# First-layer swiglu experts: the low parts of the weights on VectorE, the high parts of weights and rows on ScalarE

**Trace summary.** How to read it: one execution, slowest core, us unless ns; L and a number is a source line. 1 busy time by engine, 2 the same in 40 slices (tenths; PEclk the granted TensorE clock), 3 DMA queues, 4 the chain that set the end, 5 groups by cost and what they waited for, 6 DMA issues and landing times. The chain is left out here.

```text
span 3677.2 us, 45117 instructions
## 1 busy us (share of the span) xinstructions
PE 3026.3 (82%) x14970; PEld 1727.0 (47%) x14971; DVE 2416.0 (66%) x3826; ACT 1327.0 (36%) x1575; POOL 871.3 (24%) x530
## 2 busy tenths in 40 slices
PE   7814888845998997699889899897899999999986
PEld 4502677745998996122223223221444444444443
DVE  4567677535666665667667677683677777776773
ACT  2200121121444442055545455455244444443331
POOL 1200566503445442110110110100211121121210
PEclk9955899956999998599999999999899999999998
DMA  3100333351222222423313303300100111011011
GB/s 119 69 30 6 75 88 88 49 195 41 64 58 61 71 34 54 74 29 59 59 14 59 69 5 60 56 8 23 39 30 10 44 44 44 10 56 55 6 44 58
DMA packets 121862, 189.35 MB, mean 51 GB/s; under 512 B 35453, under 2 KB 85650, under 8 KB 115280
## 3 DMA queue, kind: packets, MB, share of 16 engines
q1 hardware_dynamic: 94960, 152.80, 16.1%
q0 software_dynamic: 26752, 34.64, 5.8%
HBM read 124.65 MB, written 61.08 MB: 51 GB/s over the span
## 5 line engine op out<-in xcount | busy, mean ns | idle before, releaser
L2015 DVE TENSOR_REDUCE main_neg_max_half<-main_test 128x1 f32<-128x512 f32 x1024 | 652.2, 685 | 236.1 <-PE main_test L1838 222.4
L1945 ACT ACTIVATE main_probs<-main_score 128x1024 f32<-128x1024 f32 x512 | 501.2, 1022 | 436.1 <-PE main_score L1853 435.6
L1838 PE MATMUL main_test<-main_k_stack,main_q_stack 96*128 96x512 bf16 x1024 | 386.4, 409 | 114.1 <-DVE main_neg_max_half L2015 72.0
L2544 ACT ACTIVATE packed_probs<-packed_score 128x1024 f32<-128x1024 f32 x256 | 262.4, 1025 | 400.2 <-PE packed_score L2424 397.1
L2663 DVE TENSOR_REDUCE packed_neg_max_half<-packed_test 128x1 f32<-128x512 f32 x512 | 333.2, 685 | 96.9 <-PE packed_test L2405 92.8
L1838 PEld LDWEIGHTS main_test<-main_k_stack,main_q_stack 96*128 96x128 bf16 x1024 | 85.9, 98 | 520.6 <-DVE main_neg_max_half L2015 464.6
L1853 PE MATMUL main_score<-main_q_stack,main_k_stack 98*128 98x512 bf16 x1024 | 312.6, 389 | 19.8 <-ACT main_mod L1929 6.0
L1865 PE MATMUL main_acc<-main_probs,main_v 128*32 128x512 f32 x2048 | 278.6, 614 | 6.4 <-DVE main_context L2007 4.3
L2436 PE MATMUL packed_acc<-packed_probs,packed_v 128*64 128x512 f32 x1024 | 266.1, 628 | 0.0
L2405 PE MATMUL packed_test<-packed_k_a,packed_q_a 128*128 128x512 f32 x512 | 209.9, 452 | 56.6 <-DVE packed_neg_max_half L2663 45.9
L2608 POOL TENSOR_TENSOR packed_q_a<-packed_raw_q,packed_q_a 64x1024 fp32r<-64x1024 f32 x32 | 76.4, 2388 | 666.6 <-DVE packed_k_a L2660 619.8
(11 more groups left out here) (398 smaller groups left out, 6504.9 us busy)
## 6 DMA issues: line engine op xcount, KB each, us to landing
keep_ffn_w_raw<-in_l_w SPq DMA_DIRECT2D x16, 1024.0 KB, 5.9
keep_ffn_w_raw<-in_l_w SPq DMA_DIRECT2D x24, 512.0 KB, 4.5
main_q_stack<-scratch_q_parts SPq DMA_DIRECT2D x48, 256.0 KB, 9.8
main_k_stack<-scratch_k_parts SPq DMA_DIRECT2D x48, 256.0 KB, 19.3
packed_rden<-scratch_rden SPq DMA_DIRECT2D x32, 256.0 KB, 3.5
scratch_q_parts<-main_parts SPq DMA_DIRECT2D x8, 768.0 KB, 4.0
scratch_k_parts<-main_parts SPq DMA_DIRECT2D x8, 768.0 KB, 6.1
scratch_xn<-linattn_xn SPq DMA_DIRECT2D x4, 1024.0 KB, 6.6
```

Source lines behind the costliest of these rows:

```text
L1838: pe.matmul(take_test()[:, :], q_stack[0:STACK, h, t * P:(t + 1) * P], k_stack[0:STACK, h, chunk_at(chunk)], start=True, stop=True).then_i ...
L1945: act.activation(probs[t % 2][j][:, :], take_unit()[:, :], ACT.Exp).then_inc(unit_used, 1)
L2015: dve.tensor_reduce(neg_max_half[:, x // QC, x % QC:x % QC + 1], take_test()[:, :], AX.X, ALU.max, negate=True).then_inc(test_used, 1)
L2544: act.activation(probs[h % 2][t % RING][:, :], take_unit()[:, :], ACT.Exp).then_inc(unit_used, 1)
```

**Starting point.**

| what | before |
|---|---|
| time, median of 3 | 3670.18 us |
| the profiled execution: its time, its span | 3678.91 us, 3677.2 us |
| busy over the whole span: TensorE, VectorE, ScalarE, GpSimd | 82%, 66%, 36%, 24% |
| busy in 420 to 470 us, inside the stage: TensorE, VectorE, ScalarE, GpSimd | 43.29, 32.96, 9.73, 31.43 of 50 us |
| TensorE at L813 waits for the low part of h (L852), whole stage | 40.5 us in 14 waits, longest 5.7 us |
| TensorE at L804 waits for VectorE's product (L848), whole stage | 9.7 us in 9 waits, longest 2.7 us |
| duration of L850 (min, median, max of 64) | 426, 474, 8050 ns |
| ScalarE, one activation of 128x1024 in f32 (L1945) | 1022 ns |

**Reference program.**

```python
NUM_EXPERTS = 8
CAPACITY = 1024
...
scores = jax.nn.softmax(xt @ wg, axis=-1)
top_scores, sel = jax.lax.top_k(scores.T, CAPACITY)
token_idx = sel.reshape(-1)
routed = xt[token_idx] * top_scores.reshape(-1, 1)
routed = routed.reshape(NUM_EXPERTS, CAPACITY, dim)
h = jax.nn.silu(jnp.einsum('ecd,edh->ech', routed, w1)) * jnp.einsum('ecd,edh->ech', routed, w3)
routed_out = jnp.einsum('ech,ehd->ecd', h, w2).reshape(-1, dim)
out = jnp.zeros_like(xt).at[token_idx].add(routed_out)
```

**Patch.** GpSimd no longer makes the low parts of the weights. VectorE makes them, one weight after each of the first three hidden tiles of the last block of an expert. The high parts of the weights move from VectorE to ScalarE, still after the first block. The high part of the transposed rows moves from VectorE to ScalarE too, so that VectorE has only its low part left.

```diff
--- before.py
+++ after.py
@@ -682,6 +682,7 @@
         gathered = m.sem("gathered")
         scaled = m.sem("scaled")
         transposed = m.sem("transposed")
+        rowsT_high = m.sem("rowsT_high")
         rowsT_ready = m.sem("rowsT_ready")
         up_done = m.sem("up_done")
         silu_done = m.sem("silu_done")
@@ -721,13 +722,6 @@
             @block.gpsimd
             def _(pool):
 
-                def low_parts(e, i):
-                    pool.wait_ge(high_done, FIRST + e)
-                    pool.nop(nofuse=True)
-                    for n in raw:
-                        last = pool.tensor_tensor(w[n][i][1][:, :, :], raw[n][:, :, :], w[n][i][0][:, :, :].bitcast(F32), ALU.subtract)
-                    last.then_inc(low_done, 1)
-
                 def gather(j):
                     pool.wait_ge(listed, j + 1)
                     wait(pool, transposed, j)
@@ -746,8 +740,6 @@
                 def expert(e, i, last):
                     for k in range(BLOCKS):
                         one_block(e * BLOCKS + k)
-                        if k == 0 and not last:
-                            low_parts(e + 1, 1 - i)
 
 
                 pool.dma_start(d["start"], keep.ident[0:1, :]).then_inc(added, FIRST_DMA)
@@ -774,13 +766,28 @@
                         act.activation(act_h[t % 2][:, :], up["w1"][t % 2][:, :], ACT.Silu).then_inc(silu_done, 1)
                         if t == 0:
                             scale(j + 1)
+                    high_rowsT(j + 1)
+
+                def high_rowsT(j):
+                    act.wait_ge(transposed, j + 1)
+                    wait(act, up_done, j * HT)
+                    act.activation(flat(rowsT[0]), turned[:, :], ACT.Copy).then_inc(rowsT_high, 1)
+
+                def high_parts(e, i):
+                    act.wait_ge(raw_in, e * 16 * len(raw))
+                    for n in raw:
+                        last = act.activation(w[n][i][0][:, :, :], raw[n][:, :, :], ACT.Copy)
+                    last.then_inc(high_done, 1)
 
                 def expert(e, i, last):
                     for k in range(BLOCKS):
                         one_block(e * BLOCKS + k)
+                        if k == 0 and not last:
+                            high_parts(e + 1, 1 - i)
 
                 act.wait_ge(listed, 1)
                 scale(0)
+                high_rowsT(0)
                 all_experts(act, expert)
 
             @block.tensor
@@ -824,24 +831,22 @@
             @block.vector
             def _(dve):
 
-                def high_parts(e, i):
-                    dve.wait_ge(raw_in, e * 16 * len(raw))
-                    for n in raw:
-                        last = dve.tensor_copy(w[n][i][0][:, :, :], raw[n][:, :, :])
-                    last.then_inc(high_done, 1)
+                def low_part(e, i, n):
+                    if n == "w1":
+                        dve.wait_ge(high_done, FIRST + e)
+                    last = dve.tensor_tensor(w[n][i][1][:, :, :], raw[n][:, :, :], w[n][i][0][:, :, :].bitcast(F32), ALU.subtract)
+                    if n == "w2":
+                        last.then_inc(low_done, 1)
 
                 def list_block(j):
                     dve.tensor_copy(gate[:, :], columns(keep.slot_gate)[:, bass.ds(j * WB, WB)])
                     dve.tensor_copy(gather_token[:, :], columns(keep.slot_token)[:, bass.ds(j * WB, WB)]).then_inc(listed, 1)
 
                 def split_rowsT(j):
-                    dve.wait_ge(transposed, j + 1)
-                    wait(dve, up_done, j * HT)
-                    dve.tensor_copy(flat(rowsT[0]), turned[:, :])
-                    dve.drain()
+                    dve.wait_ge(rowsT_high, j + 1)
                     dve.tensor_tensor(flat(rowsT[1]), turned[:, :], flat(rowsT[0]).bitcast(F32), ALU.subtract).then_inc(rowsT_ready, 1)
 
-                def one_block(j):
+                def one_block(j, lows=None):
                     wait(dve, down_done, FIRST + j)
                     for t in range(HT):
                         dve.wait_ge(silu_done, j * HT + t + 1)
@@ -850,6 +855,8 @@
                         dve.tensor_copy(h[0][:, t, :], hT[:, t, :])
                         dve.drain()
                         dve.tensor_tensor(h[1][:, t, :], hT[:, t, :], h[0][:, t, :].bitcast(F32), ALU.subtract).then_inc(h_split, 1)
+                        if lows and t < len(raw):
+                            low_part(*lows, tuple(raw)[t])
                     split_rowsT(j + 1)
                     list_block(j + 2)
                     wait(dve, added, FIRST_DMA + j * 16 * WB)
@@ -860,9 +867,7 @@
 
                 def expert(e, i, last):
                     for k in range(BLOCKS):
-                        one_block(e * BLOCKS + k)
-                        if k == 0 and not last:
-                            high_parts(e + 1, 1 - i)
+                        one_block(e * BLOCKS + k, (e + 1, 1 - i) if k == BLOCKS - 1 and not last else None)
 
 
                 dve.memset(keep.slot_token[:, EXP:, :], 0)
```

**Outcome.** Run time went down by 1.5%.

| | before | after |
|---|---|---|
| time, median of 4 runs each | 3670.05 us (3666.67 to 3674.67) | 3613.43 us (3611.6 to 3616.9) |
| ratio | 1 | 0.9846, 95% interval 0.9829 to 0.9863 |
| span of the profiled execution | 3677.2 us | 3610.8 us |
| TensorE at the down product waits for the low part of h | 40.5 us in 14 waits, longest 5.7 us | 8.3 us in 7 waits, longest 1.2 us |
| VectorE's copy of h (min, median, max of 64) | 426, 474, 8050 ns | 426, 428, 724 ns |

The changed kernel is faster by 56.6 us. The first part of its page says that GpSimd and VectorE have less to do than before (821.7 against 871.3 us, 2356.1 against 2416.0) and ScalarE more (1367.1 against 1327.0); the gain can't be read from such sums, as they say nothing of who waits.

What follows compares the result with a forecast made beforehand. The prediction took TensorE to bound the stage. From 3670 us it took off 64 us of loss and added back 13 us for VectorE's subtractions: 3619 us, 8 in 10 between 3606 and 3637 us.

Steps and rivals of the forecast that it cites:

- The loss that goes away: Last block of seven experts: without GpSimd's subtractions, the frozen copy and clock dip go, 9.2 us each, 64 us saved.
- What VectorE's subtractions give back: Last block: three subtractions at 1.23 us delay the fourth hidden tile; TensorE waits some 1.8 us, 13 us lost in all.
- ScalarE's additions hide: ScalarE's added copies, 1.0 us per block's rows and 3.1 us per expert's weights, hide in the down product (about 5.8 us).
- The earlier row list: Next row list released about 1.2 us earlier, ending the 0.8 us product wait in last blocks, counted inside the 9.2.
- The way to end slower: Last blocks: VectorE's subtractions beside GpSimd's indirect DMAs take 3.7 us, not 1.2; 20 us slower, 3690 us; slower: chance 0.03.

**Why the prediction was right.**

The main cause of the measured outcome is the end of a freeze. In the kernel before, GpSimd's three subtractions for the next expert's low parts (7.54 us in a row) held one VectorE operation on h for 8.03 us in each of the seven experts during which the next one's weights are split, and TensorE, which bounds the stage, waited 5.5 to 5.7 us for it each time. With only these subtractions moved to VectorE the kernel had a ratio of 0.9901 to the one before, 36 of the whole change's 57 us. With only them put back on GpSimd, the rest of the change kept, the 8.03 us operations returned and the ratio was 0.9971.

**The loss that goes away.** Each expert has two blocks of rows, and the freeze falls into the last one. The prediction took that block's excess over an undisturbed one, 9.2 us in the pair that it read, as lost in each of seven experts: 64 us. Over all seven the last blocks took 27.28 us and the first blocks between them 17.87 us: 9.4 us, 66 us in all. Right. In the block it read, 6.7 us of the excess were TensorE's waits (5.68, 0.23 and 0.81 us); the other 2.5 us are matmuls at the lower clock behind the long wait, where five microseconds had a mean granted clock of 0.64. This last share is worked out from the trace, no run isolates it. The Trainium skill, page "SBUF — State Buffer", section "SBUF: two separate sides", has VectorE and GpSimd share a pair of memory ports under an exclusive lock, and counts among the VectorE operations that need it those in a two-port mode and, against a GpSimd operation that reads SBUF, those with two SBUF inputs. That agrees with the trace in so far as a copy was frozen for 8.03 us, and the maximum of two inputs put in its place for 8.28 us; no run shows the ports themselves. By the same sentence whoever starts first holds the lock. Here the profile has VectorE's operation start 0.19 us ahead of GpSimd's, and it is the one that waited, for all three subtractions, and ended 0.29 us behind them. The two pieces add up to 0.48 us, the usual length of the copy, as if it had been stopped midway. Whether the start in the profile is the moment at which the lock is taken, no run here tells.

**What VectorE's subtractions give back.** Predicted: 1.23 us each, the fourth tile of h late by some 1.8 us, 13 us in all. Measured: 1.22 us each, the last block 1.37 us longer than the first (19.19 against 17.82 us), 9.6 us in all; TensorE waited 1.15 to 1.24 us for h. The mechanism was right, its size 3 us too high. Not all of this is the price of the subtractions: with the same subtractions on VectorE, both kinds of high parts there too, and only the list of the next rows written earlier, the last block was 0.80 us longer than the first (18.57 against 17.77 us).

**ScalarE's additions hide.** Right: the row copy took 1.03 us on ScalarE and the three weights together 2.94 us, beside the predicted 1.0 and 3.1. With the weights' high parts put back on VectorE the ratio was 0.9831, beside 0.9837 for the change on the same chip, no difference that can be told.

**The earlier row list.** With the row copy gone from VectorE, its list of the next rows comes about 1.2 us earlier. The prediction gave that 0.8 us in each last block, inside the 9.2, and no term of its own. This is the step that was mis-sized. With the low parts alone moved, the last blocks took 20.75 us instead of 19.19, the first 18.89 instead of 17.82 and the final one (the sixteenth block, behind which no weights are prepared) 23.50 instead of 19.71: 7 x (1.56 + 1.07) + 3.79 = 22 us that hang on the moves of the high parts to ScalarE. The chain is: VectorE's list of the next rows, GpSimd's gather, ScalarE's scaling, and behind it in ScalarE's order the Silu of the second tile. Once the freeze is gone a first block begins sooner after the list, and this chain becomes its limit. That an earlier list is enough was shown by a kernel that moved the low parts alone, gave ScalarE nothing and only wrote the list ahead of the row split: ratio 0.9813, and TensorE's waits for VectorE's product, 15.4 us without the earlier list, were 0.3 us. The forecast of the whole held because it compared blocks with an undisturbed block of before, which assumes this chain away, and the real change does remove it. That part was luck: the prediction did not see that without the earlier list a third of the gain would stay out.

**The final block** had no term in the prediction. It fell from 21.97 to 19.71 us, 2.3 us. It did so too with the low parts on GpSimd (19.60 us), so it comes with the moves to ScalarE; and with neither move, but the list written earlier, it was 18.43 us, so here too the list is the likely cause. The sum with measured terms, 66 - 9.6 + 2.3 = 59 us, fits the 59.3 us by which the stage shrank in the two traces, from its first result copy to its last, and lies near the 56.6 us between the medians.

**The way to end slower** asked for VectorE's subtractions to be slowed to 3.7 us beside GpSimd's indirect DMAs. All twenty-one took 1218 to 1221 ns, and 14 of them ran beside such a DMA. GpSimd's arithmetic froze VectorE's operation on h; its indirect DMAs did not stretch these subtractions.

**What to carry to other kernels.**

Look at the longest instance of an operation, not at its mean or median: a median of 474 ns beside a longest of 8050 ns pointed at the larger part of this case. Before giving GpSimd arithmetic "because it is idle", ask what VectorE does meanwhile and who waits for that; three subtractions for which TensorE itself never waited made its last blocks 8.5 us longer than the first ones with the list early, and 9.4 us with the list late. And issue what starts a long chain (here a list of 4 columns, 0.16 us) ahead of the larger work of the same engine: that alone, with the low parts moved, did about as well as giving two kinds of copies to another engine, or better (0.9813 against 0.9837 on the same chip, with intervals that overlap a little).

**What was not expected of the hardware.**

A VectorE operation was held through three GpSimd instructions in a row, not through one: in all seven experts of the kernel before it lasted 8.03 to 8.05 us with GpSimd's stretch at 7.54 to 7.57 us, and it got no turn between them. Nor did a two-input operation fare better than the copy (8.28 to 8.72 us, where one alone takes 0.69). GpSimd's indirect DMAs did something much smaller, and only to the one-input copy: in the changed kernel the 27 copies of h that met none took 0.43 us each, and the 37 that met one took 0.43 to 0.72 us. A wait of 1.16 us on TensorE left the granted clock at 1.00, one of 5.68 us was followed by a mean of 0.64 over five microseconds.
